# A second attention with three score banks, one bank for six small tasks, and the split of maxima on GpSimd

### Which function is being tuned?

```python
x = x + attn0(ln(x)); x = x + experts(ln(x))
def mha(x, Wq, bq, Wk, bk, Wv, bv, Wo, bo):
    q = einsum('bse,hde->bhsd', x, Wq) + bq   # k and v likewise
    scores = einsum('bhsd,bhtd->bhst', q, k) / sqrt(8)
    w = softmax(scores)
    o = einsum('bhst,bhtd->bhsd', w, v)
    return o.transpose(0, 2, 1, 3).reshape(B, S, 128) @ Wo.T + bo
x = x + mha(ln(x)); x = x + ffn(ln(x))
```

### Which lines change?

The scores get a third bank (of `n % 3`), taken from `tail`. The six small tasks (values, two turns of the output, turned maxima, turn back, projection) use `side` one after the other, at steps 1, 5, 7, 9, 12 and 15. The two turns of the output become matmuls with the identity instead of transposes. The split of the maxima into two float16 halves moves from VectorE (two instructions) to GpSimd (three). The projection of queries and keys comes one step earlier on TensorE and ScalarE, at step 11, and VectorE's low half stays at step 12, so it comes one step behind. For batch 0 alone, VectorE adds the experts' rows and normalises, in GpSimd's place. The constant rows `fresh` of the first four batches are written ahead of the loop.

```diff
-STEP_X, STEP_QK = 8, 12
+STEP_X, STEP_QK = 8, 11
+SIDE_STEPS = (("v", 2, 1), ("turn", -1, 5), ("turn again", -1, 7), ("m", 1, 9), ("back", -1, 12), ("out", -1, 15))
...
-    work, scores, wide, tail, side = banks[0:3], banks[3:5], banks[5], banks[6], banks[7]
+    work, scores, wide, side = banks[0:3], banks[3:6], banks[6], banks[7]
...
     # GpSimd
+        def split_maxima(j):
+            pool.wait_ge(work_done, emptied("max", j, H1 - 1))
+            if j > 0:
+                pool.wait_ge(side_full, beside("m", j - 1))
+            chain.link(g.tensor_scalar(scaled[:, :, :, :], stat[:, j % 2, :, :, :], -1.0 / ONE_K, None, ALU.mult))
+            chain.link(g.tensor_copy(m_split[:, :, 0, :, :], scaled[:, :, :, :]))
+            g.tensor_tensor(m_split[:, :, 1, :, :], scaled[:, :, :, :], m_split[:, :, 0, :, :],
+                            ALU.subtract).then_inc(m_ready, 1)
...
     # VectorE
+        def add_experts(j):
+            for k in range(TOP):
+                for i in range(2):
+                    x, to = tile(j, i), 2 * j + i
+                    dve.wait_ge(fetched[2 * k + i], 16 * (j + 1))
+                    if k:
+                        dve.wait_ge(added_first, i + 1)
+                    ins = d.scalar_tensor_tensor(x, rows[:, k, i, :], weight[:, k, to:to + 1], x, ALU.mult, ALU.add)
+                    ins.then_inc(added if k else added_first, 1)
+        def norm(j):
+            dve.wait_ge(rstd_ready, j + 1)
+            for t in range(2):
+                d.tensor_scalar(xn[:, t, 0:D - 1], tile(j, t)[:, 0:D - 1], meanvar[:, t, 0:1], rstd[:, t:t + 1],
+                                ALU.subtract, ALU.mult).then_inc(xn_ready, 1)
...
-        def split_maxima(j):
...
-                if s == H1 - 1 - AHEAD and exists(b + 1):
-                    split_maxima(b + 1)
...
-                if s == STEP_QK and exists(b + 3):
+                if s == STEP_QK + 1 and exists(b + 3):
                     low_qk(b + 3)
...
     # TensorE
-            if n >= 2:
-                pe.wait_ge(prob_ready, n - 1)
+            if n >= 3:
+                pe.wait_ge(prob_ready, n - 2)
...
             for g in range(NG1):
-                ins = t.transpose(tail[:, P * g:P * g + P], oT[:, b % 2, g, P * i:P * i + P], ident[:, :])
-            ins.then_inc(tail_full, 1)
+                ins = t.matmul(side[:, P * g:P * g + P], oT[:, b % 2, g, P * i:P * i + P], ident[:, :],
+                               start=True, stop=True)
+            ins.then_inc(side_full, 1)
```

More of the change, by code:

```diff
@@ L1431, in ring_order, with emptied_order, numbered, moved_by @@
                 yield "qk", b + 3, 0
-RING1 = {task: n for n, task in enumerate(t for t in ring_order() if 0 <= t[1] < B)}
-SIDE1 = {task: n for n, task in enumerate((kind, j) for b in range(-4, B + 1) for kind, j in (("m", b + 1), ("v", b + 3))
-                                          if 0 <= j < B)}
+def emptied_order():
+    for b in range(-4, B + 1):
+        for s in range(H1):
+            yield "max", *max_at(b, s)
+            if s == STEP_X:
+                yield "x", b + 3, 0
+            if s == STEP_QK + 1:
+                yield "qk", b + 3, 0
+def numbered(order):
+    return {task: n for n, task in enumerate(task for task in order if 0 <= task[1] < B)}
+SIDE_STEPS = (("v", 2, 1), ("turn", -1, 5), ("turn again", -1, 7), ("m", 1, 9), ("back", -1, 12), ("out", -1, 15))
+FILLED1, EMPTIED1 = numbered(ring_order()), numbered(emptied_order())
+PLACES1 = list(FILLED1)
+SIDE1 = numbered((kind, b + later) for b in range(-4, B + 1) for kind, later, s in SIDE_STEPS)
+def moved_by(j):
+    return 16 * (SETS1 + (SPREADS - 1) * (j + 1) + max(0, j + 1 - SETS1))
 def attention1_constants(nc, chain, minus_half, qk, va, fresh):
@@ L1472, in attention1 @@
     stat = sb("stat4", [P, 2, PG1, NG1, 2], FP32)
+    scaled = sb("scaled4", [P, PG1, NG1, 2], FP32)
     m_split = sb("m_split", [P, PG1, 2, NG1, 2], F16)
@@ L1480, in attention1 @@
     fetched, added, bo_added = [sem(f"fetched{i}") for i in range(4)], sem("added"), sem("bo_added")
+    added_first = sem("added_first")
     var_ready, rstd_ready, xn_ready = sem("var4"), sem("rstd4s"), sem("xn4s")
@@ L1484, in attention1, with filled, emptied, beside @@
     side_full, side_done = sem("side_full4"), sem("side_done4")
-    m_ready, m_turned, m_moved = sem("m_ready4"), sem("m_turned4"), sem("m_moved4")
+    m_ready, m_moved = sem("m_ready4"), sem("m_moved4")
     scores_full, prob_ready = sem("scores_full4"), sem("prob_ready4")
     pv_full, oT_ready = sem("pv_full4"), sem("oT_ready")
-    tail_full, tail_done, oT2_ready = sem("tail_full"), sem("tail_done"), sem("oT2_ready")
     def exists(b):
         return 0 <= b < B
-    def ring(kind, j, i=0):
-        return RING1[kind, j, i]
+    def filled(kind, j, i=0):
+        return FILLED1[kind, j, i] + 1
+    def emptied(kind, j, i=0):
+        return EMPTIED1[kind, j, i] + 1
+    def beside(kind, j):
+        return SIDE1[kind, j] + 1
     def bank_of(kind, j, i=0):
-        return work[RING1[kind, j, i] % 3]
+        return work[FILLED1[kind, j, i] % 3]
     def tile(b, t):
@@ L1506, in move_maxima @@
         def move_maxima(j):
-            sp.wait_ge(m_turned, j + 1)
+            sp.wait_ge(side_done, beside("m", j))
             sp.dma_start(qk[3::16, j % SETS1, :, 0, :], m_rows[:, :]).then_inc(m_moved, 16)
@@ L1514, in move_qk @@
                 sp.wait_ge(scores_full, H1 * (j - SETS1 + 1))
-            sp.dma_start(qk[3::16, n, :, :, :], fresh[:, :, :]).then_inc(qk_moved, 16)
+                make_fresh(n)
             sp.dma_start(qk[0::4, n, :, :, :], high[:, :, :]).then_inc(qk_moved, 16)
@@ L1518, in move_qk, with make_fresh @@
             sp.dma_start(qk[2::4, n, :, 0, :], high[:, 0, :]).then_inc(qk_moved, 16)
-            sp.wait_ge(work_done, ring("qk", j) + 1)
+            sp.wait_ge(work_done, emptied("qk", j))
             sp.dma_start(qk[1::4, n, :, 0, :], low[:, 0, :]).then_inc(qk_moved, 16)
             sp.dma_start(qk[2::4, n, :, 1, :], low[:, 1, :]).then_inc(qk_moved, 16)
+        def make_fresh(n):
+            sp.dma_start(qk[3::16, n, :, :, :], fresh[:, :, :]).then_inc(qk_moved, 16)
+        for n in range(SETS1):
+            make_fresh(n)
         for b in range(-4, B + 1):
@@ L1527, in _ @@
                 move_qk(b + 3)
-        sp.wait_ge(qk_moved, 16 * SPREADS * B)
+        sp.wait_ge(qk_moved, moved_by(B - 1))
         sp.wait_ge(m_moved, 16 * B)
@@ L1557, in norm @@
             g.tensor_tensor(rstd[:, :], var_eps[:, :], minus_half[:, :], ALU.pow).then_inc(rstd_ready, 1)
+            if j == 0:
+                return
             pool.wait_ge(rstd_ready, j + 1)
-            if j > 0:
-                pool.wait_ge(work_full, ring("x", j - 1) + 1)
+            pool.wait_ge(work_full, filled("x", j - 1))
             for t in range(2):
@@ L1571, in _ @@
         for b in range(-4, B + 1):
+            if b == -3:
+                norm(0)
             if exists(b + 4):
@@ L1574, in _ @@
                 fetch(b + 4, 0, 1)
-            if exists(b + 3):
+            if 0 < b + 3 < B:
                 norm(b + 3)
+            if exists(b + 1):
+                split_maxima(b + 1)
             if exists(b + 4):
@@ L1581, in _ @@
                 add_bo(b + 3)
-            if exists(b + 4):
+            if 0 < b + 4 < B:
                 add_experts(b + 4)
@@ L1589, in high_x @@
         def high_x(j):
-            act.wait_ge(work_full, ring("x", j) + 1)
+            act.wait_ge(work_full, filled("x", j))
             s.activation(xT[:, 0, :], bank_of("x", j)[:, 0:S], ACT.Copy, scale=XS).then_inc(x_high, 1)
         def high_qk(j):
-            act.wait_ge(work_full, ring("qk", j) + 1)
+            act.wait_ge(work_full, filled("qk", j))
             if j > 0:
-                act.wait_ge(qk_moved, 16 * SPREADS * j)
+                act.wait_ge(qk_moved, moved_by(j - 1))
             s.activation(high[:, :, :], bank_of("qk", j)[:, :].rearrange("p (j s) -> p j s", j=2),
@@ L1600, in values @@
         def values(j):
-            act.wait_ge(side_full, SIDE1["v", j] + 1)
+            act.wait_ge(side_full, beside("v", j))
             if j >= SETS1:
@@ L1607, in turned_maxima @@
         def turned_maxima(j):
-            act.wait_ge(side_full, SIDE1["m", j] + 1)
+            act.wait_ge(side_full, beside("m", j))
             if j > 0:
                 act.wait_ge(m_moved, 16 * j)
-            s.activation(m_rows[:, :], side[0:2 * H1, 0:S], ACT.Copy).then_inc(m_turned, 1)
-            act.wait_ge(m_turned, j + 1)
-            act.sem_inc(side_done, 1)
+            s.activation(m_rows[:, :], side[0:2 * H1, 0:S], ACT.Copy).then_inc(side_done, 1)
         def exp(b, h):
@@ L1619, in exp @@
                 act.wait_ge(pv_full, n // PG1 - 1)
-            s.activation(prob[:, h % (2 * PG1), :], scores[h % 2][:, :], ACT.Exp, scale=SM1).then_inc(prob_ready, 1)
```

(96 more changed lines are left out.)

### Where does the old version spend its time?

The page is one execution under the profiler, slowest core; times in us unless marked ns, Lnnn a source line. Parts: engine busy times, 40 slices in busy tenths (PEclk is TensorE's granted clock), DMA queues, the critical chain, the costliest instruction groups (busy, mean ns, idle before and its releaser), DMA issues. The chain is left out here.

```text
span 1163.5 us, 26336 instructions
## 1 busy us (share of the span) xinstructions
PE 955.1 (82%) x9024; PEld 691.7 (59%) x9024; DVE 828.4 (71%) x1931; ACT 690.2 (59%) x1320; POOL 501.9 (43%) x608
## 2 busy tenths in 40 slices
PE   4889998999999898974169988881898888888487
PEld 3677887878878787864036655660344444443265
DVE  5676678788888788745157777751879999983495
ACT  3675666766766566630056676650357777777385
POOL 4353454747474646454510001117756666610132
PEclk9798999999999999986579999995569999999599
DMA  8332322221121221110223322111111111110012
GB/s 183 76 84 69 81 74 52 52 45 50 44 55 42 57 45 52 39 35 21 61 80 115 100 74 77 50 46 37 50 35 45 50 50 50 50 32 3 0 28 46
DMA packets 104561, 65.09 MB, mean 56 GB/s; under 512 B 17684, under 2 KB 100085, under 8 KB 104465
## 3 DMA queue, kind: packets, MB, share of 16 engines
q1 hardware_dynamic: 88384, 45.59, 15.9%
q0 software_dynamic: 5760, 13.02, 3.4%
q10 hardware_dynamic: 10320, 5.24, 1.6%
HBM read 29.43 MB, written 18.87 MB: 42 GB/s over the span
## 5 line engine op out<-in xcount | busy, mean ns | idle before, releaser
L438 POOL TENSOR_TENSOR prob_l<-prob,prob_h 128x512 f16<-128x512 f32 x128 | 148.7, 1162 | 195.3 <-ACT prob_h L530 144.0
L1620 ACT ACTIVATE prob<-bank 128x512 f32<-128x512 f32 x256 | 150.0, 604 | 50.8 <-PE bank L1794 45.9
L1687 DVE TENSOR_REDUCE stat<-bank 128x2 f32<-128x512 f32 x256 | 165.7, 684 | 19.0 <-PE bank L1804 17.9
L527 ACT ACTIVATE prob<-bank,mask 128x512 f32<-128x512 f32 x128 | 88.1, 688 | 90.0 <-PE bank L934 87.7
L979 PE MATMUL bank<-u_out,o 128*128 128x128 f32 x1024 | 140.4, 282 | 0.2 <-DVE o L695 0.2
L661 DVE TENSOR_TENSOR q<-bank,q 128x512 f16<-128x512 f32 x128 | 87.7, 687 | 61.8 <-ACT q L518 60.7
L979 PEld LDWEIGHTS bank<-u_out,o 128*128 128x128 f32 x1024 | 128.9, 198 | 1.8 <-DVE o L695 0.4
L1794 PE MATMUL bank<-qk 32*128 32x256 f16 x512 | 95.1, 284 | 23.1 <-ACT prob L1620 21.8
L934 PE MATMUL bank<-q,xk 128*128 128x256 f16 x768 | 106.0, 275 | 5.6 <-DMA q<-m_neg 5.3
L1804 PE MATMUL bank<-qk 32*128 32x256 f16 x512 | 90.1, 297 | 12.6 <-DMA qk<-low 6.0
L666 DVE TENSOR_REDUCE stat<-bank 128x4 f32<-128x512 f32 x128 | 86.0, 687 | 19.7 <-PE bank L913 18.4
(11 more groups left out here) (237 smaller groups left out, 2576.3 us busy)
## 6 DMA issues: line engine op xcount, KB each, us to landing
comb<-xs SPq DMA_DIRECT2D x128, 64.0 KB, 2.1
comb<-rows SPq DMA_DIRECT2D x128, 64.0 KB, 2.3
slots<-zeros ACTq DMA_DIRECT2D x5, 1024.0 KB, 5.9
x_raw<-slots SPq DMA_DIRECT2D x8, 640.0 KB, 5.0
w_raw<-in_w SPq DMA_DIRECT2D x8, 512.0 KB, 3.8
expert_out<-y POOLq DMA_DIRECT2D x16, 256.0 KB, 3.9
rows<-xs SPq DMA_DIRECT2D x64, 32.0 KB
w_raw<-in_w SPq DMA_DIRECT2D x32, 64.0 KB, 3.6
```

The costliest lines, as they stand in the source:

```text
L438: g.tensor_tensor(prob_l[:, u % 2, :], prob[:, u % 2, :], prob_h[:, u % 2, :], ALU.subtract).then_inc(low_ready, 1)
L527: s.activation(prob[:, u % 2, :], scores[u % 2][:, :], ACT.Exp, bias=mask[:, u:u + 1], scale=SM0)
L1620: s.activation(prob[:, h % (2 * PG1), :], scores[h % 2][:, :], ACT.Exp, scale=SM1).then_inc(prob_ready, 1)
L1687: d.tensor_reduce(stat[:, j % 2, h % PG1, h // PG1, :], bank_of("max", j, h)[:, :].rearrange("p (t k) -> p t k", t=2), AX.X, ALU.max).then ...
```

### What were the times without the change?

| what | before |
|---|---|
| median of three runs | 1159.7 us (1159.67 to 1160.62) |
| profiled execution, its own time | 1165.17 us |
| span of the profile | 1163.5 us |
| granted TensorE clock, mean over the span | 0.913 |
| first and last score matmul of the second attention | 835.2 and 1076.9 us from the span's start |
| busy, share of the span: TensorE, VectorE, ScalarE, GpSimd | 82%, 71%, 59%, 43% |

### What happened to the run time?

New time over old: 0.9881, so faster.

The changed kernel takes 1147.46 us (median of 6 runs, 1145.58 to 1151.79) against 1159.34 us before: a ratio of 0.9881, 95% interval 0.9846 to 0.9916, so 11.9 us less. The profiled execution before took 1165.17 us, 5.8 us above its median, at a mean granted clock of 0.913; that of the changed kernel took 1147.90 us at 0.927. So the two traces differ by more (1163.5 to 1146.3 us of span) than the medians do, and the trace before shows an execution slower than all six of its measured ones.

A forecast was written before the change was run, and what follows sets the result against it. The prediction took the limit to move from VectorE to TensorE, at about 14.2 us a batch: about 9 us less in full flow, 3 us less in the fill, 3 us more for first batches and tail, so 1151 us (1141 to 1161).

The forecast's parts named there:

- VectorE's floor: Second attention, full flow: VectorE alone, without split and idle time, could go at about 13.6 us a batch.
- The dearer turns move the limit to TensorE: Output turns as matmuls: eight records, about 1.25 us, some 0.6 us more each, 1.2 us a batch, making TensorE the limit.
- The batch, 14.2 us: Second attention, full flow: about 14.2 us a batch, 0.65 us less over some fourteen batches, about 9 us.
- ends that would overlap: TensorE's 14.5 us a batch: part is pipeline ends at waits that can be overlapped.
- a slower end: Step 5: weighing then dear turn drain banks; TensorE needs 15.3 us a batch, kernel about 1165 us; slower had chance 0.16.
- The low half's 0.68 us: VectorE's idle wait for ScalarE's high half, 0.68 us before each low half: one step between them saves most of it.
- The third score bank: Scores: a third bank lets TensorE run one head further ahead of ScalarE; no size given.
- The fill, 3 us: Fill: batch 0 loses GpSimd's normalisation of 1.66 us and the fetches ahead of it, put at 3 us.
- The first batches and the tail, 3 us dearer: First batches at half clock and the last batch's unshared tail pay the dearer turns, about 3 us.

### Why was the prediction right, and which of its steps were wrong?

The forecast was 1151 us (1141 to 1161); the kernel took 1147.46, against 1159.34 before. The direction and the range held; three of the terms did not: the gain of a batch in full flow, the saving at the low half, and the sign of the first batches and the tail.

**The main cause.** VectorE set the pace of the kernel before, and the change takes the split of the maxima off it. With that move alone, made on the kernel before, a batch fell from 14.87 to 14.26 us, which is slightly more than the 0.57 us of VectorE's work that had gone. With the split put back on VectorE in the changed kernel, a batch rose from 14.53 to 15.04 us and the kernel to 1156.11 us (0.995 of before, 0.9914 to 0.9985), and TensorE's clock rose 22 us after the first score matmul in place of 12; put back, the split took VectorE 0.95 us and not 0.57, so this price is above that of the split as it had been.

Over the whole stage, from 298.6 us before to 282.9 after in the traces, the split is worth 6.5 us alone and 8.3 when it is put back, about half of the gain. The kernel's own time says less: with the split alone moved it came to 0.9892 of before (0.9856 to 0.9929), where the whole change reaches 0.9881 (0.9846 to 0.9916), but 6.4 us of that kernel's lead in its trace had arisen ahead of the stage, where the programs are the same, and its last batches lost 5.6 us, with 10 us of them at half clock. All the rest of the change together, on top of the split, makes a batch slower, 14.53 against 14.26 us; it gives time back in the fill, in the first batches and at the stage's end.

**VectorE's floor: near, but not shown to be a floor.** The forecast put it at 14.87 - 1.25 = 13.6 us a batch, for a VectorE without the split and the idle time. With the two turns put back to transposes a batch took 13.53 us. There VectorE still waited 0.28 us a batch for a turn, and TensorE was as busy as VectorE, 28.40 and 28.43 us of 30; what VectorE alone could reach no run shows.

**The dearer turns move the limit to TensorE: right.** The forecast said eight records and about 0.6 us more for each of the two turns. Its 1.25 us for eight records follows from no row (twice the projection's 0.71 us would be 1.42); they measured 1.16 us against 0.65, so 0.51 more. Putting the transposes back took 1.00 us off a batch (14.53 to 13.53) and brought the kernel to 1127.67 us. These turns are the largest loss that the change carries with it: with transposes in their place the kernel lay 36.6 us, or 2.9%, under the median of before on the same chip (1164.3), where the change as it stands gains 1.2% by its own ratio.

**The batch, 14.2 us: mis-sized.** It measured 14.53 us, so the gain was 0.34 us, not 0.65; eleven batches in full flow gave 3.6 us, and with the last four 5.0, where 9 had been put. The forecast had summed TensorE's work to 14.5 us a batch and then taken off 0.3 for ends that would overlap. In the trace TensorE was busy 28.37 of 30 us, so 13.7 us of a batch, and idle for the other 0.8. VectorE meanwhile waited 0.78 us in each batch for the first turn, which stands behind a weighing: the place that the forecast had named for a slower end, with 15.3 us a batch. Which of TensorE's waits cost the 0.3 us no run takes apart.

**The low half's 0.68 us: wrong as a saving of this change.** With the low half put back into the step of the high half, VectorE's wait for the high half returned at 0.43 us, but a batch took 14.57 us in place of 14.53. With TensorE as the limit the wait cost nothing that shows; that it would have counted with VectorE as the limit is likely, but no run shows it.

**The third score bank: right in sign, left without a size.** With two banks a batch took 15.19 us in place of 14.53. Its 0.66 us pays for two thirds of the dearer turns.

**The fill, 3 us: right.** The first score matmul came 3.5 us earlier in the stage, 2.3 of them by VectorE doing batch 0's sums and normalisation; the other 1.2 us no run takes apart.

**The first batches and the tail, 3 us dearer: wrong in sign.** From the first score matmul to the residual addition of the first batch the changed kernel took 30.8 us, not 38.0, and the last four batches 48.0, not 49.4. The forecast had counted the dearer turns at half clock and had taken the length of half clock as given. It isn't: the clock rose about 30 us after the first score before and about 12 us after it in the changed kernel. Neither the third bank, nor batch 0, nor the turns bring this about; with each of them undone it still rose 11 to 13 us after the first score. With the split on VectorE it rose at 22 and 30 us, with the split on GpSimd at 11 to 18. In both traces with the split on VectorE TensorE waits for a maximum right behind it, 0.30 and 0.34 us. It had other gaps too (0.34 and 0.26 us for the exp in the kernel before), so that the gap behind the split is what holds the clock back is argued from those traces, not shown by a run that changes the gap alone. What brings the rest, from 18 to 12 us, stays open. Each of these rises is read from one execution, and the kernel before varies: on one chip its runs went from 1156.07 us at a mean clock of 0.921 to 1170.76 at 0.906.

So the total came close in part by luck, because errors met: by the traces, the full flow and the end gave 5.0 us where 9 had been put, and the first batches gave 7.2 where 3 had been taken off. With the 3.5 of the fill that makes 15.7 us in the stage, more than the 11.9 us between the medians. The profiled execution before lay 5.8 us above its median, so the 7.2 us of the first batches may be more than a median execution gains.

### What carries over to other kernels?

Two engines were both about 90% busy here, and one set the pace: 0.57 us taken off it made a batch 0.61 us shorter, while 0.43 us of idle time put back on the same engine, once the other had become the limit, cost 0.04. When a change takes work off one engine and adds it to the next, count both ends: here 0.6 us a batch was won on VectorE and 1.0 us paid on TensorE for replacing transposes by float32 matmuls, and a third score bank, worth 0.66 us, made up for part of it. The time at half clock belongs in the sum as a quantity that the change can move.

### What did the hardware show beyond that?

The second instruction of the split (two inputs in SBUF) took 0.19 us on VectorE in full flow before, but 0.77 us in the changed kernel with the split put back on VectorE. There it began at 963.42 us, within a fetch of GpSimd that ran from 963.05 to 964.07 us, and ended at 964.19, just behind it; in the first batch of the kernel before it took 0.68 us, from 843.45 to 844.13, and there too it began within a fetch (843.00 to 844.03) and ended just behind it. In full flow before it fell between two fetches, ending at 925.22 where the next began at 925.32. So where the two meet this tiny instruction ends behind GpSimd's, and its price depends on where GpSimd's fetch falls. The fetch takes its row numbers from `take`, which lies in SBUF. The Trainium skill, "SBUF — State Buffer", section "Who interferes with whom", says that a VectorE instruction with two SBUF inputs contends with a GpSimd instruction that reads SBUF and that the later one blocks until the other ends; this trace agrees, with 0.77 us against 0.19.
